# Scan stage: C times B read from its PSUM bank while weighing, one chunk further ahead

## The diff under test

The multiplication reads C times B from bank b_x and not from a copy, so the copy takes 320 columns and not 448. The next turn_x, which overwrites the bank, now waits for the weighing of the chunk in it, and keep_x no longer waits for a weighing. In turn q VectorE weighs chunk q+2 and not q+1. XW, the scaled x for the state, is left out in the last chunk of each batch. The constant RAMP and the order of the first instructions ahead of the loop change with it.

```diff
--- before.py
+++ after.py
@@ -761,7 +761,7 @@
         XC = [mem.sb(f"mb_xbc{u}", P, 3, N) for u in range(2)]
         CT = [mem.sb(f"mb_ct{u}", P, N) for u in range(2)]
         ZS = [mem.sb(f"mb_z{u}", P, T, INNER) for u in range(2)]
-        XH = [mem.sb(f"mb_xh{k}", P, 448) for k in range(3)]
+        XH = [mem.sb(f"mb_xh{k}", P, 320) for k in range(3)]
         ES = [mem.sb(f"mb_seg_exp{k}", P, HEADS, P) for k in range(4)]
         SEG = [mem.sb(f"mb_seg_rows{u}", P, T * P + HEADS * P, dt=F32R) for u in range(2)]
         XDT = [mem.sb(f"mb_xdt{k}", P, INNER) for k in range(2)]
@@ -818,7 +818,7 @@
 
             return (*b_pj, b_x, b_seg, b_pj[0])[k] if b == 0 else b_pj[slot(b, k)]
 
-        RAMP = 3
+        RAMP = 0
 
         def own_quarter(b):
 
@@ -914,6 +914,7 @@
                     u, at = b % 2, slice(c * P, (c + 1) * P)
                     pe.wait_ge(S("xbc_ready"), 3 * b + 3)
                     wait(pe, S("xh_ready"), q)
+                    wait(pe, S("m_ready"), q)
                     for g in range(2):
                         pe.transpose(b_x[:, g * P:(g + 1) * P], XC[u][:, g, at], m.IDENT[:, :])
                     pe.transpose(b_x[:, 256:384], XC[u][:, 2, at], m.IDENT[:, :])
@@ -924,7 +925,7 @@
                 def outputs(q):
                     b, c = place(q)
                     bank = b_y[q % 2]
-                    pe.wait_ge(S("x_scaled"), 3 * q + 2)
+                    pe.wait_ge(S("x_scaled"), 3 * q + (2 if c < T - 1 else 1))
                     if c < T - 1:
                         wait(pe, S("states_done"), states_before(q))
                         if c == 2:
@@ -990,12 +991,12 @@
                 project(1, 0)
                 turn_x(0)
                 project(1, 1)
-                turn_x(1)
                 own_rows(0)
                 pe.wait_ge(S("cum_low"), 1)
                 pe.wait_ge(S("own_copied"), 1)
                 seg(0)
                 project(1, 2)
+                turn_x(1)
                 seg(1)
                 turn_x(2)
                 def segs(q):
@@ -1086,10 +1087,9 @@
                     act.wait_ge(S("x_turned"), q + 1)
 
                     wait(act, S("x_scaled"), 3 * (q - 2))
-                    wait(act, S("m_ready"), q - 2)
                     if q >= 3:
                         wait(act, S("state_products"), states_before(q - 2))
-                    act.activation(XH[q % 3][:, :], b_x[:, 0:448], ACT.Copy).then_inc(S("xh_ready"), 1)
+                    act.activation(XH[q % 3][:, :], b_x[:, 0:320], ACT.Copy).then_inc(S("xh_ready"), 1)
 
                 def keep_y(q):
                     act.wait_ge(S("y_turned"), q + 1)
@@ -1133,12 +1133,13 @@
                     silu(0, g)
                 for k in range(2):
                     gate(0, k)
-                for k in range(2):
-                    tap(1, k)
-                    keep_x(k)
+                tap(1, 0)
+                keep_x(0)
+                tap(1, 1)
                 keep_own(0)
                 seg_rows(0)
                 exp(0)
+                keep_x(1)
                 seg_rows(1)
                 exp(1)
                 for q in range(Q + 3):
@@ -1185,9 +1186,11 @@
                     pool.wait_ge(S("xh_ready"), q + 1)
                     xh = heads(XH[q % 3][:, 0:INNER])
                     pool.tensor_tensor(heads(XDT[k][:, :]), xh, over_heads(m.DTS, q), ALU.mult).then_inc(S("x_scaled"), 1)
-                    pool.tensor_tensor(heads(XW[k][:, :]), xh, over_heads(m.DD, q), ALU.mult).then_inc(S("x_scaled"), 1)
+                    last = q % T == T - 1
+                    if not last:
+                        pool.tensor_tensor(heads(XW[k][:, :]), xh, over_heads(m.DD, q), ALU.mult).then_inc(S("x_scaled"), 1)
                     pool.tensor_tensor(heads(XD[q % 3][:, :]), xh, m.DH[:, :].unsqueeze(2).broadcast_to([P, HEADS, HD]),
-                                       ALU.mult).then_inc(S("x_scaled"), 1)
+                                       ALU.mult).then_inc(S("x_scaled"), 2 if last else 1)
 
                 def add_off(q):
 
@@ -1263,7 +1266,7 @@
                     dve.wait_ge(S("xh_ready"), q + 1)
                     dve.wait_ge(S("seg_exp"), q + 1)
                     es = ES[q % 4][:, :, :]
-                    dve.tensor_tensor(es, es, XH[q % 3][:, 320:448].unsqueeze(1).broadcast_to([P, HEADS, P]),
+                    dve.tensor_tensor(es, es, b_x[:, 320:448].unsqueeze(1).broadcast_to([P, HEADS, P]),
                                       ALU.mult).then_inc(S("m_ready"), 1)
 
                 def decay(q):
@@ -1364,7 +1367,10 @@
                     b, c = place(q)
 
                     ahead = {0: (b + 1, 2), 1: (B, 0), 2: (b + 2, 0), 3: (b + 2, 1)}[c]
-                    weigh(q + 1)
+                    if q <= RAMP + 1:
+                        weigh(q + 1)
+                    if q > RAMP:
+                        weigh(q + 2)
                     if 1 <= q <= Q:
                         sum_y(q - 1)
                     if c in (1, 2) and q < Q:
```

## The program it belongs to

```python
xh, Bmat, Cmat = jnp.split(xBC, [D_INNER, D_INNER + D_STATE], axis=-1)
Lmat = jnp.exp(segsum(dA))
xdt = xh * dtc[..., None]
Y_diag = jnp.einsum('bcln,bcsn,bhcls,bcshp->bclhp', Cc, Bc, Lmat, xdt)
decay_states = jnp.exp(A_cum[..., -1:] - A_cum)
states = jnp.einsum('bcln,bhcl,bclhp->bchpn', Bc, decay_states, xdt)
def step(h, inp):
    s, d = inp
    return (h * d[..., None, None] + s, h)
...
Y_off = jnp.einsum('bcln,bchpn,bhcl->bclhp', Cc, prevs, jnp.exp(A_cum))
Y = (Y_diag + Y_off + xh * D[:, None]).reshape(Bsz, L, D_INNER)
Y = Y * jax.nn.silu(z)
Y = Y * jax.lax.rsqrt(jnp.mean(Y * Y, axis=-1, keepdims=True) + EPS) * norm_w
```

## The kernel as it stood

| what | value |
|---|---|
| time, median of 3 runs | 731.88 us (730.93 to 732.35) |
| the profiled execution: its time, and the span of its slowest core | 731.19 us, 729.4 us |
| busy over the span: PE, DVE, ACT, POOL | 87%, 82%, 63%, 63% |
| busy in 400 to 417 us, in the scan loop: PE, DVE, ACT, POOL | 16.39, 16.22, 14.44, 15.01 of 17 us |
| weigh, L1266: 64 times, mean | 872 ns |
| granted TensorE clock in 400 to 417 us | 1.00 |

### Its profile

The page is one execution under the profiler, slowest core; times in us unless marked ns, Lnnn a source line. Parts: engine busy times, 40 slices in busy tenths (PEclk is TensorE's granted clock), DMA queues, the critical chain, the costliest instruction groups (busy, mean ns, idle before and its releaser), DMA issues. The chain is left out here.

```text
span 729.4 us, 13886 instructions; the slowest of 8 cores (721.2 to 729.4 us)
## 1 busy us (share of the span) xinstructions
PE 631.5 (87%) x3959; PEld 543.3 (74%) x3959; DVE 595.5 (82%) x1642; ACT 460.1 (63%) x944; POOL 457.8 (63%) x561
## 2 busy tenths in 40 slices
PE   3678898898978678999999999999996979996885
PEld 3457797888977567888888888888895467895563
DVE  5588989999976667899999999999975676724995
ACT  0268656665863577888888888888872223314662
POOL 3356656674763227888888888888898362401543
PEclk9989879998978679999999999999999789998996
DMA  7720000000000000000000000000000000000000
GB/s 187 190 61 2 1 2 1 1 1 1 2 1 1 8 19 9 10 11 10 11 10 11 10 10 11 10 11 10 10 9 1 0 1 0 2 0 1 1 1 29
DMA packets 21291, 12.25 MB, mean 17 GB/s; under 512 B 5048, under 2 KB 19360, under 8 KB 21216
## 3 DMA queue, kind: packets, MB, share of 16 engines
q1 hardware_dynamic: 19584, 11.10, 6.0%
q10 hardware_dynamic: 1632, 0.27, 0.2%
HBM read 8.47 MB, written 0.79 MB: 13 GB/s over the span
## 5 line engine op out<-in xcount | busy, mean ns | idle before, releaser
L395 POOL TENSOR_TENSOR gat_masked<-gat_masked,gat_leaky 128x512 f32<-128x512 f32 x64 | 81.2, 1270 | 70.9 <-ACT gat_leaky L673 70.6
L1254 DVE SCALAR_TENSOR_TENSOR mb_conv<-mb_b_proj,conv_w,mb_conv 128x511 f32<-128x511 f32 (+1 forms) x141 | 104.2, 743 | 6.5 <-ACT mb_conv L1047 3.9
L600 PE MATMUL gat_b_o<-gat_wh,gat_probs_t 128*128 128x128 f32 x512 | 77.7, 300 | 3.6 <-DVE gat_probs_t L465 1.8
L600 PEld LDWEIGHTS gat_b_o<-gat_wh,gat_probs_t 128*128 128x128 f32 x512 | 70.5, 213 | 6.1 <-ACT gat_probs_t L688 3.3
L1206 POOL TENSOR_TENSOR mb_y_gated<-mb_y,mb_z 128x256 f32<-128x256 f32 x64 | 51.7, 808 | 33.5 <-DVE mb_y L1304 33.5
L941 PEld LDWEIGHTS mb_b_y<-mb_xdt,mb_seg_exp 128*128 128x128 f32 x512 | 67.3, 192 | 3.4
L941 PE MATMUL mb_b_y<-mb_xdt,mb_seg_exp 128*128 128x64 f32 x512 | 64.0, 268 | 0.0
L1266 DVE TENSOR_TENSOR mb_seg_exp<-mb_seg_exp,mb_xh 128x512 f32<-128x512 f32 x64 | 55.8, 872 | 5.1 <-ACT mb_seg_exp L1080 5.1
L1187 POOL TENSOR_TENSOR mb_xdt<-mb_xh,dt 128x256 f32<-128x256 f32 x64 | 40.5, 633 | 22.2 <-ACT mb_xh L1092 16.6
L673 ACT ACTIVATE gat_leaky<-gat_masked,gat_wh 128x512 f32<-128x512 f32 x64 | 45.5, 716 | 6.5 <-DVE gat_top L442 6.5
L1080 ACT ACTIVATE mb_seg_exp<-mb_b_seg 128x512 f32<-128x512 f32 x64 | 38.3, 599 | 16.6 <-PE mb_b_seg L906 15.9
(11 more groups left out here) (334 smaller groups left out, 2023.7 us busy)
## 6 DMA issues: line engine op xcount, KB each, us to landing
X<-in_x SPq DMA_DIRECT2D x16, 256.0 KB, 6.2
mb_ct<-mb_xbc SPq DMA_DIRECT2D x16, 128.0 KB, 2.2
seg_rows_in<-cum_rows SPq DMA_DIRECT2D x128, 2.0 KB
adj<-in_adj SPq DMA_DIRECT2D x4, 256.0 KB, 4.8
w<-in_L_ffn_W SPq DMA_DIRECT2D x2, 512.0 KB
seg_rows_in<-cum_rows SPq DMA_DIRECT2D x64, 4.0 KB
w<-in_L_ffn_Wo SPq DMA_DIRECT2D x1, 512.0 KB
out<-ex_out SPq DMA_DIRECT2D x2, 256.0 KB, 2.3
```

The lines of the kernel that those rows point to most:

```text
L395: pool.tensor_tensor(z, z, V[:, t, :], ALU.add).then_inc(S("scored"), 1)
L600: mm = pe.matmul(b_o[u][:, t * P:(t + 1) * P], PT[t % 2][:, s, :], WH[b % RING][:, s, 0:128], start=(s == 0), stop=(s == T - 1))
L1254: op = dve.scalar_tensor_tensor(out=dst, in0=bank_of(b, k)[:, 0:N - back], scalar=m.CW[:, g, 3 - back:4 - back], in1=dst, op0=ALU.mult, op ...
```

## Timing with the edit

Change in run time: +8.3%.

The changed kernel takes 793.38 us (median of 4 runs, 790.67 to 800.14) against 731.54 us before: a ratio of 1.083 with a 95% interval of 1.080 to 1.086. The 800.14 is of a run in which one die had a lower granted clock, and the ratio leaves it out. The time went up by 62 us. The forecast was slower by 36 us, with a range that ended at 782.

What follows compares the result with a forecast made beforehand. VectorE was taken as the limit before, then the weighing's tie to ScalarE's same-turn copy: 7.15 + 5.5 + 8.7 = 21.3 us a batch, 2.8 more, some 38 us over the batches, giving 768 us, range 735 to 782.

Steps and rivals of the forecast that it cites:

- VectorE sets the pace, and weighing from PSUM saves some 11 us: Scan loop: VectorE is busy 16.22 of 17 us; with all weighings about 0.7 us it saves 11 us in all.
- GpSimd's dropped product is worth nothing: Scan loop: GpSimd drops one product a batch, but is not the limit; no saving was counted.
- ScalarE's lag is not slack, since its copy hangs on VectorE: Scan loop: ScalarE can't run ahead, so weighing distances grow from 4.99 to 7.15 us and from 4.42 to 5.5.
- The remaining two turns save 0.4 us and take 8.7: Scan loop, turns from c = 2 to 3 and 3 to 0: together 9.1 us before, 0.4 less after.
- Fifteen batches less a little at the ends, 38 us: Whole scan loop: 2.8 us more a batch, over 15 batches minus a little at the ends, some 38 us.

## Afterwards

### Why the prediction was right in its direction and too small in its size

The main cause of the measured outcome: in each turn VectorE begins with a weighing (the product of the exponentials with C times B) that now needs the copy which ScalarE makes in that same turn, while that copy depends, through TensorE, on what VectorE does behind the weighing. The waits became a closed loop. With only this order changed, and C times B still read from SBUF, the kernel took 803.4 us; with all of the change but the weighing moved behind the state it took 742.0 us instead of 793.4. VectorE's idle time ahead of its weighings went from 5.1 to 81.6 us. The smaller second cause is a slower start, 11.3 us.

Step by step (c is the place of a turn's chunk in its batch; finish is VectorE's update of X, turn_y TensorE's transposition of y, a tap one instruction of the convolution):

- *VectorE sets the pace, and weighing from PSUM saves some 11 us.* The size was right: 64 weighings fell from a mean of 872 to 687 ns, which is 11.8 us. The reason given for it was right only in part. With the order of weighing alone changed, and both inputs still in SBUF, the mean on one core was already 750 ns, and GpSimd's products into XD and XW took 612 and 611 ns in the scan loop where they had taken 773 and 738 before; in the changed kernel they took 612 and 613. What reading PSUM does shows where the order is the same: with the weighing behind the state in both, the mean was 870 ns with two SBUF inputs and 685 with one in PSUM. The Trainium skill, "GPSIMD Engine Reference", section "Specifications", says that GpSimd's SBUF interfaces are shared with VectorE, with contention, among other cases, when a VectorE instruction has two SBUF inputs. A weighing with one input in PSUM is not such a case; the trace agrees: in the loop its durations were spread over 677 to 1109 ns in the kernel before, with two SBUF inputs, and lie within 686 to 689 ns in the changed one. The 11 us did not show as a gain, since an engine that waits in a loop is not paced by its work. Whether the kernel would gain from reading PSUM in the old order was not run.
- *GpSimd's dropped product is worth nothing.* Right: the kernel with that part alone took 730.3 us, ratio 1.000.
- *ScalarE's lag is not slack, since its copy hangs on VectorE.* Right, and shown by the order of weighing alone. For the time from one weighing's start to the next, the forecast was 7.15 us from the turn with c = 1 to that with c = 2, and 7.09 was measured; from c = 0 to c = 1 it was 5.5 and 5.38.
- *The remaining two turns save 0.4 us and take 8.7.* This step failed. They took 5.43 + 4.27 = 9.70 us. The sum had treated them as VectorE's own work alone. There too every weighing waits for the copy (0.57 us each). From c = 2 to c = 3 the missed loop goes through finish, which stands behind a tap in that turn, then turn_y on TensorE, and ScalarE's copy of y, its tap and its copy of x. With finish moved ahead of that tap alone, the kernel took 786.5 us instead of 793.4 and the distance fell from 5.43 to 4.92 us, with no idle time of VectorE left in it. From c = 3 to c = 0 ScalarE's own turn is long: it also copies a batch of inputs and 1024 columns of segment rows (0.62 and 1.05 us), and of the 4.27 us between its two copies it is idle for 0.45, waiting for segment sums. This is read from the timeline and was not tested.
- *Fifteen batches less a little at the ends, 38 us.* 38 us is 13.6 batches at 2.8 us. From the first update of X to the last the changed kernel took 53.8 us more, which is 14.7 batches at the measured 3.67: the count was nearly right. What failed is that the start was taken as free. The first update of X came 52.5 us into the stage where it had come after 41.1. The weighing's place explains the smaller part: behind the state, with the same first turns, the first update came after 49.7 us, 8.6 late. The two kernels with the first turns of before had 41.1 and 41.3 us. The first turns differ in the constant RAMP and in the order of a few instructions, and these two were not tried apart.

Put together: in the scan stage 65.1 us were lost and 38 forecast. Of the 27 us between, the mis-sized batch (3.67 for 2.8 us) makes 13, the count of batches 3 and the start 11. Outside the stage the two executions differ by 3 us the other way, and the forecast had taken 36 of its 38 us.

### What to carry to other kernels

When an instruction is moved ahead in an engine's fixed order, list what its input waits for, and ask whether any of that stands behind it in the same engine's turn. If so, the sum of that path is the new least length of the turn, whatever the busy times say. Do this for every kind of turn, also those where the lag looks small, and charge the start of the pipeline too. Where such an instruction must stay, its place in the turn can be worth more than its duration: moving it behind up to four short instructions gave back 51 of 62 us here, while weighings that were 185 ns shorter in the mean did not keep the changed kernel from losing 62.

### What the runs showed of the hardware

The granted clock of TensorE began to fall in a loop in which it had been full. Windows of one batch each of the changed kernel, with busy time of each engine, granted clock, DMA share and GB/s:

```profile
409.92:432.09 22.17, 20.04 (x127) 17.19 (x127) 17.23 (x39) 15.60 (x34) 15.02 (x24) 0.92 0.04 9
432.09:454.20 22.11, 18.54 (x127) 15.76 (x126) 17.25 (x39) 15.54 (x34) 14.96 (x24) 1.00 0.04 8
```

The kernel before had 1.00 in windows from 298 to 553 us. After, windows at 0.91 or 0.92, which is part of the time at 1.2 GHz instead of 2.4, alternate with full ones over most of the loop. TensorE had idled more in such a loop (waits of up to 2 us for VectorE), and it cost nothing there: the batch at 0.92 took 22.17 us and the next 22.11. In the kernel with the order of weighing alone it did cost something. Windows of 23 us, cores 1 and 6, and below each the matmuls of own_rows, on which the path from c = 1 to c = 2 depends:

```profile
449.00:472.00 23.00, 20.04 (x128) 17.44 (x126) 17.60 (x40) 16.13 (x34) 15.71 (x26) 0.93 0.04 9
...
454.23 1.11 PE L975 MATMUL mb_b_cs<-own_rows_turned,L 128*128 128x64 f32 x8 [1.99 <-DVE mb_state L1289]
```

```profile
449.00:472.00 23.00, 20.90 (x120) 18.58 (x118) 15.88 (x36) 15.14 (x31) 15.33 (x24) 0.81 0.04 8
...
460.97 1.94 PE L975 MATMUL mb_b_cs<-own_rows_turned,L 128*128 128x64 f32 x8 [2.00 <-DVE mb_state L1289]
```

TensorE had waited 2 us for VectorE on both cores. On core 6 the granted clock from 461 to 467 us was 0.50, the level of 1.2 GHz, and these matmuls took 1.94 us for 1.11. The distance from c = 1 to c = 2 was then 8.06 us, where it was 7.19 in the turns with a full clock, and such a batch of core 6 took 8.06 + 6.06 + 4.39 + 5.74 = 24.25 us where most of core 1 took 22.86. The spans of the two cores were 801.7 and 784.1 us, with mean clocks of 0.892 and 0.934; of the 17.6 us between them 12.8 lie in the scan stage (398.0 us for 385.2). So the same wait can fall together with a lower clock on one core and not on another. Why the cores parted was not tested.
